# Expert-weight splits and routing logits inside the two-way attention, and expert slots in blocks of 256

**Profile.** How to read it: one execution, slowest core, us unless ns; L and a number is a source line. 1 busy time by engine, 2 the same in 40 slices (tenths; PEclk the granted TensorE clock), 3 DMA queues, 4 the chain that set the end, 5 groups by cost and what they waited for, 6 DMA issues and landing times. The chain is left out here.

```text
span 1748.5 us, 27935 instructions
## 1 busy us (share of the span) xinstructions
PE 1449.6 (83%) x9456; PEld 845.8 (48%) x9485; DVE 884.0 (51%) x2018; ACT 548.7 (31%) x1103; POOL 323.4 (18%) x278
## 2 busy tenths in 40 slices
PE   7679999598873499999944659989899969899997
PEld 4346565355543478787723531333333324444544
DVE  3544451354435545444477459666565143636453
ACT  1023336111123233333322220645464622222221
POOL 0020000062217244444075210000000010101000
PEclk9879989788985699999956775998899989999999
DMA  6975310331206244444042056140400040000000
GB/s 156 196 170 80 109 44 2 124 124 51 69 12 204 73 136 135 135 135 124 25 154 62 24 97 92 74 49 13 61 1 1 1 197 1 12 0 12 0 12 12
DMA packets 73794, 130.22 MB, mean 74 GB/s; under 512 B 8723, under 2 KB 53644, under 8 KB 72428
## 3 DMA queue, kind: packets, MB, share of 16 engines
q1 hardware_dynamic: 64556, 114.58, 25.2%
q0 software_dynamic: 3408, 9.31, 2.4%
q10 hardware_dynamic: 5744, 5.18, 0.9%
HBM read 93.93 MB, written 34.73 MB: 74 GB/s over the span
## 5 line engine op out<-in xcount | busy, mean ns | idle before, releaser
L2474 DVE CUSTOM_DVE_ANT_0 c_masked<-c_bank,c_masks 128x512 f32<-128x512 f32 x256 | 165.5, 689 | 70.9 <-PE c_bank L2350 70.1
L2450 ACT ACTIVATE c_probs<-c_score 128x512 f32<-128x512 f32 x256 | 145.6, 602 | 106.0 <-PE c_score L2379 99.3
L1665 PE MATMUL e_h<-e_xh,m_w 128*128 128x128 f16 x1248 | 147.0, 225 | 0.1
L1676 PE MATMUL e_y<-m_w,e_hh 128*128 x624 | 113.5, 281 | 17.2 <-issue 14.8
L1665 PE MATMUL e_h<-e_xl,m_w 128*128 128x128 f16 x624 | 126.5, 221 | 0.0
L1665 PEld LDWEIGHTS e_h<-e_xh,m_w 128*128 x1248 | 112.5, 97 | 20.7 <-issue 1.1
L2350 PE MATMUL c_bank<-c_ks,c_qs 65*128 65x512 f16 x256 | 112.9, 447 | 7.6 <-PEq L48 5.6
L2667 DVE CAST f_high<-f_hf 128x512 bf16<-128x512 f32 x96 | 44.5, 463 | 144.7 <-ACT f_hf L2648 143.6
L804 DVE TENSOR_REDUCE a_mx<-a_max 128x4 f16<-128x512 f32 (+2 forms) x192 | 79.4, 464 | 72.9 <-PE a_max L590 72.1
L1718 ACT ACTIVATE e_hf<-e_h,e_b_in 128x128 f32<-128x128 f32 x312 | 88.8, 368 | 83.5 <-PE e_h L1665 83.5
L2378 PE MATMUL c_score<-c_masks,ident 128*128 128x512 f16 x256 | 100.9, 394 | 7.7 <-DMA c_ks<-k_parts 7.0
(11 more groups left out here) (379 smaller groups left out, 2782.6 us busy)
## 6 DMA issues: line engine op xcount, KB each, us to landing
e_raw<-in_ffn_w SPq DMA_DIRECT2D x32, 352.0 KB, 4.1
m_w<-in_moe_w SPq DMA_DIRECT2D x16, 512.0 KB, 5.5
g_raw<-in_moe_w SPq DMA_DIRECT2D x16, 512.0 KB, 4.3
ffn_high<-e_raw_high SPq DMA_DIRECT2D x32, 176.0 KB, 1.8
ffn_low<-e_raw_low SPq DMA_DIRECT2D x32, 176.0 KB, 1.9
f_wl<-ffn_low SPq DMA_DIRECT2D x1, 5632.0 KB, 22.1
y_slots<-e_y ACTq DMA_DIRECT2D x39, 128.0 KB, 3.8
a_ks<-k_parts SPq DMA_DIRECT2D x16, 256.0 KB, 11.3
```

Of the source, the lines that this page charges most:

```text
L1665: last = pe.matmul(hb[half * GROUPS + g][:, n * P:(n + 1) * P], weights(ws, base + (c * HID + hc * P), P), xs[:, half, c * P:(c + 1) * P], ...
L1676: last = pe.matmul(yb[half][:, 0:D], hs[:, half, hc * P:(hc + 1) * P], weights(ws, base + (W_IN + hc * D), D), start=(hc == 0 and hs is hh ...
L2450: act.activation(probs[:, n % 2, h, :], score[p % SCORE_BANKS][:, :], ACT.Exp).then_inc(exp_done.sem, 1)
L2474: dve.tensor_tensor_reduce(masked[:, u % 2, :], banks[u % MAX_BANKS][:, :], mask_q[:, t, :], 1.0, MASKED, ALU.add, ALU.max, mx[:, t, h:h + ...
```

**Starting point.**

| | us |
|---|---|
| median of three runs | 1748.85 |
| the profiled execution's own time | 1750.27 |
| its span in the profile | 1748.5 |
| two-way attention, 315.5 to 528.5 us of the span | 213.0 |
| route, 528.5 to 586.8 | 58.3 |
| experts, from the end of route to the last product at 873.6 | 286.8 |

**Task.**

```python
x = _layernorm(x + _L0_attn_ref(x, ...))              # dilated attention
x = _layernorm(x + _L0_xattn_ref(x, ctx_1024, ...))   # two-way attention
x = _layernorm(x + _L0_ffn_ref(x, ...))               # mixture of experts
...                                                   # layer 1: recurrence, attention, feed-forward

def _L0_xattn_ref(c, q, w_cq, b_cq, w_c, b_c, w_q, b_q, W_l, b_l):
    cq = jnp.einsum('bcd,bqd,d->bcq', c, q, w_cq) + b_cq
    s = (c @ w_c + b_c)[:, :, None] + (q @ w_q + b_q)[:, None, :] + cq
    c2q_att = jnp.einsum('bcq,bqd->bcd', softmax(s, axis=2), q)
    b_att = softmax(jnp.max(s, axis=2), axis=1)
    q2c_att = jnp.einsum('bc,bcd->bd', b_att, c)[:, None, :]
    return concat([c, c2q_att, c * c2q_att, c * q2c_att]) @ W_l.T + b_l

def _L0_ffn_ref(x, W_gate, W_in, b_in, W_out, b_out):  # 4 x 512 tokens of 256, E = 8, K = 2, hidden 1024
    top_w, top_idx = jax.lax.top_k(jnp.einsum('bpd,de->bpe', x, W_gate), K)
    combine = jnp.einsum('bpke,bpk->bpe', one_hot(top_idx, E), softmax(top_w))
    for e in range(E):
        h = gelu(x @ W_in[e] + b_in[e])
        out += combine[..., e, None] * (h @ W_out[e] + b_out[e])
```

**Patch.**

1. In `two_way_attention` the casts of the four early experts' weights go from GpSimd to ScalarE and the subtractions to VectorE, four of each per batch. The loops over batches are unrolled.
2. The gate logits of batch i-1 and its ranks are made within the turn of batch i, those of the last batch after its turn; `route` starts from them. Equal and greater comparisons use two scratch tiles.
3. Slots are counted in 23 blocks of 256 (46 tiles of 128); the first product moves 256 columns instead of 128, the second is done for two halves of 128 slots; hidden activations keep one float32 buffer and 4 groups of 2 chunks, and the float16 halves lie in `xT`. Tables are read every 6 blocks.
4. In `route` GpSimd subtracts 10 of the 16 late parts instead of 13, VectorE 6.

```diff
 # two_way_attention
-                for n in range(EARLY_PARTS // B):          # GpSimd: cast and subtract
-                    split(i * (EARLY_PARTS // B) + n)
+            def logits(i):                                  # TensorE
+                for t in range(TILES):
+                    for c in range(KD):
+                        at = LOGITS_AT + (i * TILES + t) * EXPERTS
+                        last = pe.matmul(bank[7][:, at:at + EXPERTS], k["xT"][:, c, ...], wg[:, c, :], ...)
+                last.then_inc(logits_done.sem, 1)
                 last.then_inc(v_row.sem, 1)
+                if i >= 1:
+                    logits(i - 1)
...
+            norm.wait_finished(pe, B - 1, 0)
+            logits(B - 1)
...
+                for n in range(W_EACH):                     # ScalarE, after the copies of probs_t
+                    act.wait_ge(raw_loaded[n], i * 16 + 16)
+                    act.copy(m_early[:, part_columns(i * W_EACH + n)[0]], raw[:, n * W_PART:(n + 1) * W_PART])...
...
+            def ranks(i):                                   # VectorE: 9 operations, 128 x 256 at most
+                dve.wait_ge(logits_done.sem, logits_done.at(i, 1))
+                rank_chain.link(dve.tensor_copy(logit, bank[7][...]))
+                rank_chain.do(dve.tensor_tensor(equal, other, own, ALU.is_equal))
+                rank_chain.link(dve.tensor_tensor(greater, other, own, ALU.is_gt))
...
+            def low(i, n):
+                high, rest = part_columns(i * W_EACH + n)
+                dve.wait_ge(raw_high.sem, raw_high.at(i, n + 1))
+                dve.tensor_tensor(m_early[:, rest], raw[...], m_early[:, high], ALU.subtract)...
...
                 dve.tensor_reduce(neg_top[:, :], bank[6][0:1, :], AX.X, ALU.max, negate=True)...
+                if i >= 1:
+                    ranks(i - 1)
...                                        # low(i, 0) after cc[0], low(i, 1) after scores_left, low(i, 2..3) after add_tile 0, 1
+            ranks(B - 1)
 # route
-POOL_PARTS = 13
+POOL_PARTS = 10
-            for t in range(ALL_TILES):                      # logits of 16 tiles, then ranks, picks and chosen, all removed here
-                ...
 # experts
-SLOT_TILES = CHOICES * ALL_TILES + EXPERTS - 1
-TURN = 4
+WIDE = 2 * P
+BLOCKS_OF_SLOTS = CHOICES * B * SEQ // WIDE + EXPERTS - 1
+SLOT_TILES = 2 * BLOCKS_OF_SLOTS
+TURN = 6
-                                last = pe.matmul(hb[half * GROUPS + g][:, n * P:(n + 1) * P], weights(...), xs[:, half, c * P:(c + 1) * P], ...)
+                                last = pe.matmul(hb[g][:, n, :], weights(...), xs[:, half, c, :], ...)
-                for hc in range(HC):
-                    for hs, ws in ((hh, 0), (hl, 0), (hh, 1)):
-                        last = pe.matmul(yb[half][:, 0:D], hs[:, half, hc * P:(hc + 1) * P], weights(...), ...)
+                for s in range(2):
+                    for hc in range(HC):
+                        for hs, ws in ((hh, 0), (hl, 0), (hh, 1)):
+                            last = pe.matmul(yb[half][:, s * D:(s + 1) * D], hs[:, half, hc, s * P:(s + 1) * P], weights(...), ...)
```

More of the change, by code:

```diff
@@ L1025 @@
 W_ALL = W_IN + HC * D
+CHOICES = 2
+RANK_STEPS = 9
 W_PART = 1024
@@ L1191, in turn @@
                 last.then_inc(v_row.sem, 1)
+                if i >= 1:
+                    logits(i - 1)
                 pe.wait_ge(loaded[half].sem, two * 16 + 16)
-                for m in range(KD):
+                for c in range(KD):
                     for qt in range(TILES):
                         pe.wait_ge(t_kept.sem, t_kept.at(i, qt + 1))
-                        last = pe.matmul(bank[m][:, :], ctxb[:, half, qt, m * P:(m + 1) * P], probs_t[:, qt, :],
+                        last = pe.matmul(bank[c][:, :], ctxb[:, half, qt, c * P:(c + 1) * P], probs_t[:, qt, :],
                                          start=(qt == 0), stop=(qt == TILES - 1))
                     last.then_inc(c_done.sem, 1)
-                    if m == 0:
+                    if c == 0:
                         pe.wait_ge(top_ready.sem, top_ready.at(i, 1))
+                        if i >= 1:
+                            pe.wait_ge(rank_chain.sem, (i - 1) * RANK_STEPS + 1)
                         pe.matmul(bank[7][:, 8:9], k["ones"][0:1, :], neg_top[:, :], start=True, stop=True).then_inc(top_wide.sem, 1)
@@ L1205, in turn @@
                 for t in range(TILES):
-                    last = pe.matmul(bank[6][0:1, 0:D], e[:, t:t + 1], k["x"][:, bass.ds(i * TILES + t, 1), :].rearrange("p a d -> p (a d)"),
+                    last = pe.matmul(bank[6][0:1, 0:D], e[:, t:t + 1], k["x"][:, i * TILES + t, :],
                                      start=(t == 0), stop=(t == TILES - 1))
@@ L1235, in _ @@
             ready.tensor(pe)
[L1236 to L1240, removed]
+            pe.wait_ge(wg_loaded, 16)
+            for i in range(B):
+                turn(i // 2, i % 2, i == B - 1)
+            norm.wait_finished(pe, B - 1, 0)
+            logits(B - 1)
         @block.scalar
@@ L1244, in _ @@
             norm.start(act)
-            with act.Fori(0, B) as i:
+            for i in range(B):
                 for t in range(TILES):
@@ L1252, in _ @@
                     act.copy(probs_t[:, qt, :], bank[4 + qt % 2][:, :]).then_inc(t_kept.sem, 1)
+                for n in range(W_EACH):
+                    act.wait_ge(raw_loaded[n], i * 16 + 16)
+                    act.copy(m_early[:, part_columns(i * W_EACH + n)[0]], raw[:, n * W_PART:(n + 1) * W_PART]).then_inc(raw_high.sem, 1)
                 act.wait_ge(top_kept.sem, top_kept.at(i, 1))
                 act.activation(e[:, :], v[:, :], ACT.Exp, bias=neg_top_all[:, 0:1], accum_out=e_sum[:, :]).then_inc(e_done.sem, 1)
-                for m in range(KD):
-                    act.wait_ge(c_done.sem, c_done.at(i, m + 1))
-                    act.copy(c2q[:, m, :], bank[m][:, :]).then_inc(c_kept.sem, 1)
+                for c in range(KD):
+                    act.wait_ge(c_done.sem, c_done.at(i, c + 1))
+                    act.copy(c2q[:, c, :], bank[c][:, :]).then_inc(c_kept.sem, 1)
                 norm.scalar(act, i, (bank[4], bank[5]))
@@ L1271, in scores_left @@
                                       ALU.mult, ALU.add).then_inc(cw_ready.sem, 1)
+            def ranks(i):
+                own_tiles = slice(i * TILES, (i + 1) * TILES)
+                wide = [P, TILES, EXPERTS, EXPERTS]
+                logit = m["logits"][:, own_tiles, :]
+                other, own = logit.unsqueeze(2).broadcast_to(wide), logit.unsqueeze(3).broadcast_to(wide)
+                rank = m["chosen"][:, own_tiles, :]
+                at = LOGITS_AT + i * TILES * EXPERTS
+                rank_chain.start(i)
+                dve.wait_ge(logits_done.sem, logits_done.at(i, 1))
+                rank_chain.link(dve.tensor_copy(logit, bank[7][:, at:at + TILES * EXPERTS].rearrange("p (t e) -> p t e", e=EXPERTS)))
+                rank_chain.do(dve.tensor_tensor(equal, other, own, ALU.is_equal))
+                rank_chain.link(dve.tensor_tensor(greater, other, own, ALU.is_gt))
+                dve.wait_ge(before_made, 2)
+                rank_chain.link(dve.tensor_tensor(equal, equal, m["before"][:, :, :].unsqueeze(1).broadcast_to(wide), ALU.mult))
+                rank_chain.link(dve.tensor_tensor(greater, greater, equal, ALU.add))
+                rank_chain.link(dve.tensor_reduce(rank, greater, AX.X, ALU.add))
+                for n in range(CHOICES):
+                    rank_chain.link(dve.tensor_scalar(m["pick"][n][:, own_tiles, :], rank, float(n), None, ALU.is_equal))
+                rank_chain.link(dve.tensor_tensor(rank, m["pick"][0][:, own_tiles, :], m["pick"][1][:, own_tiles, :], ALU.add))
+                rank_chain.end()
+            def low(i, n):
+                high, rest = part_columns(i * W_EACH + n)
+                dve.wait_ge(raw_high.sem, raw_high.at(i, n + 1))
+                dve.tensor_tensor(m_early[:, rest], raw[:, n * W_PART:(n + 1) * W_PART], m_early[:, high], ALU.subtract).then_inc(raw_low.sem, 1)
             def turn(i, last):
@@ L1287, in turn @@
                 dve.tensor_reduce(neg_top[:, :], bank[6][0:1, :], AX.X, ALU.max, negate=True).then_inc(top_ready.sem, 1)
+                if i >= 1:
+                    ranks(i - 1)
                 dve.wait_ge(top_wide.sem, top_wide.at(i, 1))
                 dve.tensor_copy(neg_top_all[:, :], bank[7][:, 8:9]).then_inc(top_kept.sem, 1)
-                for m in range(KD):
-                    dve.wait_ge(c_kept.sem, c_kept.at(i, m + 1))
+                for c in range(KD):
+                    dve.wait_ge(c_kept.sem, c_kept.at(i, c + 1))
                     dve.wait_ge(xb_ready.sem, xb_ready.at(i, 1))
-                    dve.tensor_tensor(cc[:, m, :], c2q[:, m, :], xb[:, m, :], ALU.mult).then_inc(cc_ready.sem, 1)
+                    dve.tensor_tensor(cc[:, c, :], c2q[:, c, :], xb[:, c, :], ALU.mult).then_inc(cc_ready.sem, 1)
+                    if c == 0:
```

(123 more changed lines are left out.)

78 lines of the change are left out of this document (41 added, 37 removed).

**Effect.** New time over old: 0.9766, so faster.

The changed kernel takes 1708.51 us, the median of four runs (1706.82 to 1711.42), against 1749.96 us for the kernel before: a ratio of 0.9766 with a 95% interval of 0.9745 to 0.9788. Its profiled execution has a span of 1708.5 us. The two traces put the 40 us by stage as follows; a stage runs from VectorE's last operation of the stage ahead, or first operation of its own, to the next such point.

What follows compares the result with a forecast made beforehand. The prediction took TensorE to bound the experts, busy 259 of 276.5 us. Experts -12 us, route -15 us and two-way attention -3 us sum to -30 us, giving 1719 us, with a range of 1700 to 1737 us.

Steps and rivals of the forecast that it cites:

- Experts: forecast -12 us: Expert stage: blocks 253 us against 258 us, 10 us off around table reads, 3 us added for gathers; -12 us.
- The steady blocks: Experts: a block of 256 takes 11.0 us, so 23 blocks take 253 us against 39 x 6.62 = 258 us.
- the rest: Experts: about 18 us of the old 276.5 us lies around register table reads, falling from ten to four; 10 us off.
- more gathers: Experts, before the first product: more gathers there add 3 us.
- Two-way attention: forecast -3 us: Two-way attention: 6 us relief in each of three turns, against 2.5 us in three turns and some 7 us after; -3 us.
- The relief of VectorE: Two-way attention: normalizations and softmax run faster without GpSimd's splits beside them; -6 us in each of three turns.
- what logits and ranks cost: Two-way attention: logits stand in TensorE's order, about 2.5 us in three turns; logits and ranks some 7 us after the last batch.
- Route: forecast -15 us: Route stage: loses logits and ranks, ten GpSimd splits instead of thirteen, six VectorE subtractions; 58.3 us becomes some 43 us.
- The strongest way to slower: VectorE's subtractions and ranks delay TensorE's tiles 8 us a turn, route keeps 58 us, experts unchanged: about 1765 us; slower 0.07.

**Why the prediction was right on the time and wrong on the experts.**

The forecast was 1719 us, 30 us less, in a range of 1700 to 1737 us; the kernel took 1708.5 us. The direction was right and the stages that gain were named, but that the time fell into the range is in part luck: two stages gained 20.7 us more than forecast, and the route stage and the unchanged code 10.6 us less. Without the second error the time would have been 1698 us, outside the range.

**Experts: forecast -12 us, measured -24.8 us.** This stage is the main cause of the outcome, and here the forecast failed in its mechanism. The steady blocks came out as said: 11.0 us forecast and 10.92 us measured, so 23 blocks take 251.2 us against 39 x 6.62 = 258.2 us, a gain of 7.0 us. The failed step was "the rest lies around the reads of the register tables, which fall from ten to four; I take 10 us off". From the first transposes to the last product the stage took 281.8 us before and 256.0 us after, so the rest fell from 23.6 to 4.8 us: 18.8 us, and not because there were fewer reads. Waits at the loop passes, where the tables are read, were 14.8 us of the old rest and 0.5 us of the new one, so the place was right; what was wrong is a fixed price for each read. With the new blocks and a read every 2 blocks the stage took 264.8 us, no longer than with every 6; with the old blocks and a read every 8 the kernel became slower, 1762.3 us against 1746.7 us. Ahead of the first transposes and behind the last product 1.0 us was lost, where 3 us had been added for more gathers.

What set the pace was TensorE's own instruction queue. The weights of a block's expert are addressed through a register, and the program calculates 32 such addresses for a first product and 16 for a second: two calculations stand in the queue for every three matmuls of 128 columns. A first product began with three matmuls in 0.17 us and went on at 0.25 us. With the addresses fixed (expert 0 everywhere) the old blocks kept 0.17 us, a block took 5.52 us instead of 6.62 us, the 14.8 us of waits at eight loop passes vanished, and the kernel took 1689.6 us instead of 1745.9 us. The change halves the calculations per slot: 256 columns share an address that served 128. TensorE, busy longer with each matmul, no longer catches up with the queue, and the passes of the loop cost 0.5 us in all. That it is the calculations and not the matmuls is shown by the new blocks with their first product issued in halves of 128 columns: twice the matmuls in it, each still addressed through a register, the same calculations, three matmuls in 0.17 us throughout and 11.04 us a block, 1713.5 us in all. The hiding has a limit: in that run one of the two loop passes waited 5.9 us again, and the expert stage took 275.6 us against 265.8 us.

A stall at a pass cost more than its idle time. In the 11 us from the end of one of them, a wait of 1.82 us, the granted clock was 0.84 in the kernel before, a mixture of 2.4 and 1.2 GHz, and the later matmuls of the second product came at half pace, every 0.21 us instead of 0.11 us; with the addresses fixed the same stretch of the span has no wait and 1.00:

```profile
646.00:657.00 11.00, 10.59 (x107) 9.06 (x108) 5.27 (x11) 2.80 (x10) 3.40 (x4) 0.84 0.42 137
```

```profile
646.00:657.00 11.00, 11.00 (x151) 10.46 (x149) 6.83 (x15) 5.27 (x19) 6.95 (x6) 1.00 0.56 179
```

The rest shrank by 4.5 us more than the waits; how much of that is the clock was not taken apart.

The Trainium skill's page "TensorE: Matmul & The Clock Gate", section "Back-to-back issue gap", gives about 81 ns for each matmul of 128 columns in a stream of weight loads and matmuls. The trace before agrees in the later part of a product, 83 ns; but the old blocks with fixed addresses and the new blocks with halves of 128 columns ran such a stream at 56 ns, so here the measurement decides: 83 ns was the pace of the queue.

**Two-way attention: forecast -3 us, measured -10.9 us.** The relief of VectorE was sized well: 6 us in each of three turns, 18 us, was forecast, and with the splits put back on GpSimd the stage took 17.1 us more. The mis-sized term is what logits and ranks cost: 2.5 us in three turns and 7 us at the end, 14.5 us, were forecast. With the splits back on GpSimd the stage took 6.3 us more than before, for logits, ranks and the unrolled loop together: 3.2 us in three turns, 3.8 us behind the last batch, and 0.7 us less ahead of them. The logits took 2.0 to 2.3 us of TensorE in a turn, 6.2 us in three, so a part of them fell into idle time too. The page "GPSIMD Engine Reference" of the Trainium skill, section "Specifications", says that GpSimd shares its SBUF interfaces with VectorE and that some VectorE instructions contend for them. The trace agrees, as far as VectorE is slowed: four normalizations took 5.40 us beside GpSimd's copy, casts and subtractions, 2.07 us beside its one copy and 1.38 us with GpSimd idle.

**Route: forecast -15 us, measured -11.6 us.** The mechanism was as said, and only the size was off: 46.7 us were measured where 43 us were forecast. Without logits and ranks VectorE's slot chain moves under GpSimd's ten splits (24.4 us), where an operation on 128x32 elements took 2.04 us instead of 0.18 us, and its six subtractions follow; VectorE is busy 42.0 of the 46.7 us.

**Later code: not in the forecast, +5.6 us.** The unchanged code behind the experts took 876.7 us against 871.0 us. In the traces of the other kernels the same code took 871.1 to 881.8 us: 871.0 to 876.4 us behind blocks of 128 (four traces) and 873.4 to 881.8 us behind blocks of 256 (five), so a part may belong to the change. The loss is not there when the masked attention begins; 4.1 us arise between its start and that of the last feed-forward, the rest behind. Why it varies was not tried.

The strongest way to slower, that VectorE's added work would delay TensorE by 8 us a turn and the route stage would keep its length, did not come about (its terms, 8 us in three or four turns on top of the forecast -3 us, add up to about 1770 to 1778 us and not to the 1765 us named): the turns went from 46 to 47 us down to 42 to 43 us, and the route stage to 46.7 us.

**What to carry to other kernels.**

When operands are addressed through a register, count the address calculations in TensorE's queue as well as its matmuls: here 128-column matmuls came every 83 ns with two calculations to three matmuls and every 56 ns without. More columns or more matmuls to an address lift that limit. Fewer loop passes did not: the old blocks in a loop body twice as long took 0.7% longer. Before moving work from GpSimd to VectorE or back, look at what VectorE does beside GpSimd's casts and subtractions: taking them away was worth 17 us of a 220 us stage, and small VectorE operations that were moved beside GpSimd's subtractions slowed from 0.18 to 2.04 us each.

**What the runs showed of the hardware that was not expected.**

Where the address calculations held TensorE's queue, a pass of the loop cost 1.6 to 2.0 us with four blocks of 128 in the body and up to 8.3 us with eight, and the queue that loads instructions moved 1.33 MB instead of 0.88 MB in the whole kernel. Without the calculations, four blocks of 128 to a pass, no wait at a pass was left. But running ahead did not always hide a pass: with the new first product in halves and 888 matmuls in the body one pass waited 5.9 us, and that queue moved 1.28 MB against 1.02 MB in the changed kernel. That reloading of code makes the long stalls is suggested by this and was not shown by itself.

The old blocks with fixed addresses, which leave out the choice of expert and so are no replacement, were the fastest of all, 1689.6 us: 39 blocks of 5.52 us are 215 us, less than 23 blocks of 10.92 us, 251 us, because the larger blocks carry 7 x 256 slots of padding instead of 7 x 128. The widening took away the queue's limit, and paid for it in padding.
